# Another order of layer 0's 3040 steps in a two-layer fused kernel

**Trace summary.** One profiled execution on the slowest core, in us unless ns is written; L12 is line 12 of the kernel. 1 busy time (PEld: TensorE's weight loads), 2 busy tenths in 40 slices (PEclk: granted clock), 3 DMA queues, 4 the chain that ended last, 5 costly groups with the idle time before them and its releaser, 6 DMA issues.

```text
span 1884.0 us, 44510 instructions
## 1 busy us (share of the span) xinstructions
PE 1687.3 (90%) x13607; PEld 1022.1 (54%) x13607; DVE 1466.0 (78%) x2770; ACT 1375.2 (73%) x3276; POOL 1403.3 (74%) x1151
## 2 busy tenths in 40 slices
PE   5889899998884879799999989989999999999897
PEld 3566566675673455246446446446455545545555
DVE  4845665757645359899899988989989989988896
ACT  3667666867751656877887887887897887895774
POOL 2433834826816058999899899899899899898996
PEclk9999999999996969899999999999999999999899
DMA  9344364364545652445436436426436446345430
GB/s 290 109 134 110 102 201 102 118 190 97 154 147 123 191 142 64 141 134 130 128 113 165 119 95 168 124 71 174 140 81 163 125 118 157 104 134 139 120 79 23
DMA packets 162137, 245.78 MB, mean 130 GB/s; under 512 B 32712, under 2 KB 107112, under 8 KB 161904
## 3 DMA queue, kind: packets, MB, share of 16 engines
q1 hardware_dynamic: 149616, 226.15, 42.6%
q0 software_dynamic: 12288, 16.79, 4.4%
HBM read 169.39 MB, written 73.47 MB: 129 GB/s over the span
## 4 chain that ended last, share of the span: by engine, by line
PE 32%; POOL 15%; issue 8%; DMA 4%; DVE 3%; SPq 2%; ACT 2%; POOLq 0%; DVEq 0%; ACTq 0%
PE bank L2268 28%; POOL HB L2213 9%; POOL HB L2219 4%; SPq L2144 2%; PE bank L2371 2%; DMA BC<-ssm_scratch 1%; DMA X<-x_scratch 1%; POOL SD L2239 1%; DVE bank L2767 1%; DVE HB L2767 1%; PE bank L2277 1%; DMA dd_scratch<-U 1%; DMA out<-X 1%; POOL U L2246 1%; PE bank L2399 1%
## 5 line engine op out<-in xcount | busy, mean ns | idle before, releaser
L2213 POOL TENSOR_TENSOR HB<-DD,BC 128x512 f32<-128x512 f32 x512 | 643.2, 1282 | 82.3 <-PE bank L2268 61.1
L2559 ACT ACTIVATE bank<-DD,A 128x512 f32<-128x512 f32 x512 | 351.9, 691 | 118.2 <-DVE HB L2772 62.0
L2219 POOL TENSOR_TENSOR HB<-HB,BC 128x512 f32<-128x512 f32 x256 | 324.8, 1282 | 19.5 <-DVE HB L2767 19.4
L2767 DVE TENSOR_TENSOR_SCAN bank<-bank,HB 128x512 f32<-128x512 f32 x256 | 311.5, 1217 | 35.1 <-ACT bank L2559 19.3
L2767 DVE TENSOR_TENSOR_SCAN HB<-bank,HB 128x512 f32<-128x512 f32 x256 | 310.4, 1212 | 20.2 <-POOL HB L2213 16.8
L695 POOL DMA_INDIRECT X<-expert_out_scratch,slot x64 | 115.2, 1800 | 134.4 <-DMA expert_out_scratch<-YS 108.2
L2772 DVE TENSOR_TENSOR HB<-bank,BC 128x512 f32<-128x512 f32 x256 | 175.7, 686 | 14.8
L2268 PE MATMUL bank<-HB,fold 128*32 128x512 f32 x1024 | 141.6, 625 | 32.9 <-POOL HB L2219 16.9
L2371 PEld LDWEIGHTS bank<-ident,PR 128*128 128x128 f32 x768 | 89.7, 144 | 75.7 <-issue 45.6
L2371 PE MATMUL bank<-ident,PR 128*128 128x128 f32 x768 | 116.6, 284 | 11.7 <-ACT PR L2597 10.2
L2268 PE MATMUL bank<-Ka,Qa 64*128 64x128 f32 (+1 forms) x768 | 113.3, 414 | 14.3 <-ACT PT L2493 14.2
(11 more groups left out here) (284 smaller groups left out, 3738.1 us busy)
## 6 DMA issues: line engine op xcount, KB each, us to landing
DD<-dd_scratch SPq DMA_DIRECT2D x512, 128.0 KB, 3.6
ROW<-row_scratch SPq DMA_DIRECT2D x64, 256.0 KB
BC<-ssm_scratch SPq DMA_DIRECT2D x128, 128.0 KB, 5.1
US<-us_scratch SPq DMA_DIRECT2D x32, 512.0 KB, 5.3
XL<-sorted_scratch SPq DMA_DIRECT2D x92, 128.0 KB, 2.6
expert_out_scratch<-YS SPq DMA_DIRECT2D x92, 128.0 KB, 1.8
us_scratch<-U SPq DMA_DIRECT2D x8, 1024.0 KB, 4.2
us_scratch<-SD SPq DMA_DIRECT2D x8, 1024.0 KB, 6.7
```

Source lines behind the costliest of these rows:

```text
L2213: done(pool.tensor_tensor(HB[:, c % HR], du, bc, ALU.mult), "dbu")
L2219: done(pool.tensor_tensor(h, h, bc, ALU.mult), "cg")
L2559: done(act.activation(PD[n % 2][:], delta, ACT.Exp, scale=A[:, k:k + 1]), "dA")
L2767: done(dve.tensor_tensor_scan(h if n % 2 else dA, dA, h, 0.0, ALU.mult, ALU.add), "scan")
```

**Old kernel.**

| | before |
|---|---|
| median of 3 runs | 1887.79 us |
| the profiled execution's own time | 1885.78 us |
| its span | 1884.0 us |
| mean granted TensorE clock | 0.960 |
| TensorE (PE) busy over the span | 1687.3 us, 90% |
| VectorE (DVE) / ScalarE (ACT) / GpSimd (POOL) busy | 78% / 73% / 74% |

**Computes.**

```python
# layer 0, attention, x of 8 x 512 x 256, 16 heads of 16, chunks of 64
q = rmsnorm(x @ Wq); k = rmsnorm(x @ Wk); v = rmsnorm(x @ Wv); g = x @ Wg
gt = jax.nn.log_sigmoid(x @ Wgt) / GATE_NORM
A = jnp.einsum('bhnid,bhnjd->bhnij', q, k) * jnp.where(mask, decay, 0.0)
o_intra = jnp.einsum('bhnij,bhnjd->bhnid', A, v)
kv = jnp.einsum('bhncd,bhnce->bhnde', kd, v)
S_new = jnp.exp(B_n)[..., None] * S + kv_n        # over the chunks, in order
o = rmsnorm(o_intra + o_cross)
return (jax.nn.silu(g) * o) @ Wo
...
# layer 0, experts: two of eight for each token
h = jax.nn.silu(jnp.einsum('etd,edh->eth', xs, w1)) * jnp.einsum('etd,edh->eth', xs, w3)
y = jnp.einsum('eth,ehd->etd', h, w2)
out = y.sum(axis=0)
```

**Modification.** Only the numbers in L0_ORDER are changed. The instructions, their operands, and the rules by which waits and PSUM banks are derived are the same; the semaphore counts and bank numbers that come out of them follow the new order. Every kind of step is touched but few go far: half of them by 12 places or less of 3040, 94% by less than 60. The largest shifts are in the last batch, where the scaled copies of V (`v1`) had numbers 2549 to 2573 and now have 2838 to 2877, behind the loads of the last group's expert tiles. In that last group the first sorting DMA (`sca`) goes from number 2345 to 2310 and the last from 2504 to 2492, the first tile load (`ld`) from 2527 to 2503 and the last from 2768 to 2715, the last expert product (`dn`) from 2865 to 2841, and the last gather (`gad`) from 3006 to 2999. Seven of the 85 rows:

```diff
 L0_ORDER = {
...
-    "x_ld": [0, 19, 42, 233, 412, 888, 1120, 1763],
+    "x_ld": [0, 19, 42, 233, 389, 908, 1119, 1690],
...
-    "su": [55, 249, 358, 911, 1072, 1658, 1824, 2427],
+    "su": [61, 251, 317, 919, 1064, 1665, 1917, 2324],
...
-    "v1": [130, 135, 133, 132, 374, 377, 375, 379, 837, 842, 840, 844, 1075, 1090, 1086, 1079, 1578, 1583, 1582,
-        1580, 1803, 1816, 1813, 1805, 2347, 2352, 2354, 2349, 2549, 2573, 2557, 2553],
+    "v1": [113, 131, 132, 129, 358, 361, 365, 359, 830, 833, 842, 836, 1098, 1101, 1106, 1103, 1593, 1597, 1604,
+        1595, 1866, 1848, 1946, 1915, 2357, 2359, 2368, 2362, 2838, 2862, 2877, 2845],
...
-    "sca": [284, 194, 217, 237, 207, 269, 265, 228, 347, 256, 294, 356, 364, 319, 359, 331, 942, 835, 892, 864, 845,
-        909, 927, 882, 986, 913, 1009, 1025, 1056, 999, 1042, 978, 1668, 1606, 1619, 1574, 1626, 1741, 1655, 1595, 1728,
-        1680, 1747, 1788, 1794, 1777, 1700, 1722, 2437, 2345, 2369, 2380, 2365, 2404, 2390, 2355, 2482, 2442, 2429,
-        2464, 2504, 2446, 2495, 2418],
+    "sca": [284, 182, 217, 191, 200, 259, 238, 228, 321, 250, 275, 347, 356, 331, 352, 308, 922, 821, 835, 867, 849,
+        890, 928, 902, 963, 917, 987, 1034, 1057, 1001, 1019, 980, 1657, 1607, 1556, 1567, 1619, 1727, 1590, 1577, 1685,
+        1628, 1734, 1707, 1768, 1763, 1702, 1718, 2437, 2369, 2310, 2351, 2434, 2391, 2323, 2403, 2465, 2445, 2336,
+        2378, 2454, 2421, 2480, 2492],
...
-    "ld": [382, 392, 400, 397, 386, 395, 415, 417, 436, 440, 420, 451, 470, 494, 487, 501, 526, 532, 534, 546, 578,
-        581, 585, 1084, 1081, 1097, 1091, 1089, 1094, 1114, 1108, 1134, 1157, 1111, 1137, 1162, 1177, 1172, 1213, 1283,
-        1222, 1280, 1237, 1321, 1313, 1324, 1810, 1819, 1822, 1811, 1815, 1812, 1835, 1858, 1861, 1869, 1866, 1843,
-        1896, 1944, 1924, 1964, 2009, 1954, 2029, 2006, 2032, 2017, 2043, 2530, 2536, 2543, 2540, 2527, 2533, 2578,
-        2569, 2581, 2595, 2561, 2574, 2670, 2664, 2614, 2655, 2680, 2650, 2726, 2705, 2768, 2739, 2747],
+    "ld": [381, 376, 372, 383, 391, 387, 444, 405, 410, 440, 422, 452, 475, 483, 508, 493, 517, 540, 526, 546, 580,
+        573, 576, 1084, 1082, 1081, 1089, 1085, 1091, 1159, 1115, 1107, 1186, 1147, 1131, 1218, 1197, 1192, 1249, 1285,
+        1189, 1272, 1252, 1323, 1313, 1336, 1808, 1795, 1797, 1801, 1811, 1804, 1841, 1831, 1839, 1854, 1835, 1827,
+        1929, 1889, 1953, 1981, 2017, 1988, 2040, 2034, 2020, 2013, 2072, 2508, 2510, 2503, 2517, 2522, 2513, 2561,
+        2533, 2537, 2543, 2553, 2540, 2603, 2625, 2649, 2629, 2601, 2617, 2694, 2715, 2702, 2667, 2698],
...
-    "dn": [438, 457, 469, 486, 481, 509, 513, 517, 545, 525, 562, 564, 560, 573, 604, 600, 613, 620, 637, 662, 658,
-        670, 673, 1163, 1158, 1196, 1204, 1211, 1259, 1256, 1248, 1291, 1276, 1327, 1306, 1302, 1349, 1368, 1355, 1394,
-        1391, 1408, 1411, 1423, 1420, 1437, 1923, 1946, 1928, 1983, 1980, 1989, 2001, 2014, 2008, 2028, 2075, 2089,
-        2062, 2086, 2114, 2078, 2102, 2138, 2140, 2139, 2144, 2167, 2181, 2634, 2630, 2646, 2654, 2671, 2688, 2727,
-        2712, 2703, 2771, 2752, 2741, 2780, 2786, 2815, 2798, 2796, 2825, 2833, 2841, 2865, 2849, 2863],
+    "dn": [467, 460, 432, 476, 487, 507, 501, 525, 544, 530, 562, 564, 557, 599, 610, 591, 615, 618, 638, 669, 657,
+        673, 683, 1204, 1162, 1145, 1223, 1199, 1250, 1270, 1255, 1283, 1288, 1327, 1321, 1297, 1355, 1364, 1343, 1397,
+        1394, 1391, 1409, 1405, 1436, 1439, 1901, 1903, 1900, 1969, 1923, 1973, 1980, 1957, 2000, 2006, 2058, 2015,
+        2078, 2080, 2075, 2096, 2111, 2123, 2126, 2137, 2140, 2155, 2168, 2607, 2590, 2587, 2644, 2631, 2627, 2676,
+        2678, 2687, 2739, 2700, 2703, 2751, 2749, 2735, 2766, 2763, 2787, 2791, 2820, 2827, 2841, 2833],
...
-    "gad": [689, 741, 698, 707, 722, 749, 788, 713, 759, 765, 804, 728, 776, 1065, 1033, 799, 1463, 1507, 1482,
-        1472, 1491, 1852, 1820, 1459, 1519, 1541, 1524, 1493, 1802, 1898, 1872, 1833, 2206, 2244, 2230, 2214, 2253,
-        2303, 2519, 2221, 2260, 2267, 2293, 2235, 2276, 2535, 2577, 2511, 2932, 2927, 2907, 2896, 2904, 2985, 2949,
-        2882, 2970, 2965, 2939, 2917, 2955, 3006, 2974, 2979],
+    "gad": [705, 698, 719, 709, 726, 783, 804, 737, 759, 791, 795, 749, 769, 1044, 1006, 773, 1466, 1457, 1492,
+        1476, 1484, 1856, 1779, 1498, 1520, 1536, 1532, 1508, 1742, 1919, 1842, 1799, 2209, 2197, 2224, 2231, 2240,
+        2290, 2519, 2217, 2246, 2284, 2251, 2262, 2274, 2502, 2569, 2494, 2911, 2897, 2885, 2875, 2928, 2966, 2905,
+        2894, 2938, 2942, 2975, 2917, 2948, 2999, 2934, 2956],
...
 }
```

More of the change, by code:

```diff
@@ L87 @@
 L0_ORDER = {
-    "x_ld": [0, 19, 42, 233, 412, 888, 1120, 1763],
-    "bn": [10, 11, 12, 9, 27, 25, 29, 30, 61, 64, 62, 59, 304, 299, 297, 312, 454, 450, 456, 447, 958, 931, 945,
-        1013, 1180, 1188, 1209, 1183, 1823, 1814, 1825, 1842],
-    "agg": [13, 32, 65, 322, 462, 1024, 1269, 1848],
[4 rows of a table removed]
[L96 to L99, removed]
[10 rows of a table removed]
@@ L110 @@
[L110 to L113, removed]
[9 rows of a table removed]
-    "vgc": [56, 73, 48, 76, 169, 183, 226, 267, 393, 678, 716, 731, 852, 889, 934, 994, 1103, 1429, 1456, 1464,
[3 rows of a table removed]
-    "qtc": [98, 120, 166, 208, 188, 282, 289, 321, 726, 806, 858, 878, 871, 1021, 1031, 1023, 1532, 1598, 1634,
[3 rows of a table removed]
@@ L131 @@
-    "ktc": [88, 121, 114, 124, 266, 268, 337, 339, 409, 773, 793, 800, 957, 954, 1044, 1054, 1421, 1592, 1584, 1570,
[40 rows of a table removed]
-    "qst": [119, 143, 185, 199, 290, 293, 301, 343, 738, 887, 898, 890, 955, 981, 996, 1022, 1495, 1552, 1672, 1625,
-        1695, 1753, 1769, 1775, 2277, 2341, 2407, 2415, 2522, 2513, 2539, 2537],
-    "qsc": [126, 146, 192, 206, 300, 298, 307, 349, 742, 897, 905, 902, 960, 988, 1000, 1027, 1497, 1568, 1675,
[11 rows of a table removed]
-    "ogt": [340, 360, 385, 371, 857, 916, 975, 944, 1048, 1369, 1442, 1378, 1599, 1673, 1737, 1699, 1778, 2121,
-        2173, 2172, 2387, 2432, 2496, 2389, 2552, 2885, 2881, 2888, 2935, 2958, 2961, 2997],
@@ L188 @@
-    "ogc": [346, 365, 399, 383, 862, 925, 1007, 947, 1070, 1373, 1447, 1384, 1607, 1677, 1764, 1704, 1826, 2159,
[15 rows of a table removed]
-    "xns": [1063, 1149, 1130, 1192, 1255, 1245, 1284, 1249, 1855, 1974, 1971, 1987, 1984, 2199, 2040, 2044, 2587,
[13 rows of a table removed]
-    "sca": [284, 194, 217, 237, 207, 269, 265, 228, 347, 256, 294, 356, 364, 319, 359, 331, 942, 835, 892, 864, 845,
[53 rows of a table removed]
-    "yst": [445, 464, 479, 497, 490, 518, 522, 529, 555, 537, 567, 575, 572, 583, 611, 609, 622, 631, 644, 671, 666,
[4 rows of a table removed]
-    "gad": [689, 741, 698, 707, 722, 749, 788, 713, 759, 765, 804, 728, 776, 1065, 1033, 799, 1463, 1507, 1482,
[3 rows of a table removed]
+    "x_ld": [0, 19, 42, 233, 389, 908, 1119, 1690],
@@ new lines @@
+    "bn": [11, 9, 12, 10, 30, 27, 25, 29, 59, 58, 60, 63, 293, 279, 283, 310, 430, 424, 428, 431, 977, 955, 975,
+        969, 1217, 1179, 1196, 1228, 1739, 1724, 1741, 1747],
+    "agg": [13, 32, 65, 316, 434, 979, 1234, 1757],
[4 rows of a table added]
+    "xta": [23, 75, 253, 658, 930, 1422, 1810, 2214],
+    "xtv": [22, 56, 261, 650, 964, 1407, 1803, 2138],
+    "sm": [26, 79, 268, 662, 972, 1428, 1816, 2219],
+    "smc": [38, 86, 277, 670, 985, 1434, 1836, 2226],
[10 rows of a table added]
+    "src": [51, 117, 379, 860, 1063, 1571, 1877, 2379],
@@ new lines @@
+    "rst": [53, 122, 394, 862, 1067, 1574, 1881, 2386],
+    "er": [67, 267, 320, 923, 1066, 1675, 1930, 2327],
+    "rld": [57, 62, 83, 87, 137, 172, 225, 272, 414, 730, 712, 777, 876, 884, 932, 1012, 1173, 1463, 1497, 1539,
[9 rows of a table added]
+    "vgc": [78, 72, 48, 64, 181, 160, 236, 273, 416, 682, 727, 722, 850, 888, 948, 1009, 1142, 1427, 1460, 1456,
[3 rows of a table added]
+    "qtc": [97, 123, 171, 167, 156, 298, 296, 337, 716, 816, 872, 869, 865, 1013, 984, 1003, 1525, 1605, 1641, 1663,
[3 rows of a table added]
+    "ktc": [94, 115, 127, 119, 271, 290, 343, 373, 415, 766, 811, 813, 946, 935, 1021, 1070, 1417, 1585, 1601, 1583,
[40 rows of a table added]
@@ new lines @@
+    "qst": [133, 147, 192, 194, 309, 299, 306, 364, 732, 889, 893, 881, 949, 962, 990, 1018, 1444, 1564, 1680, 1634,
+        1692, 1772, 1790, 1781, 2260, 2349, 2410, 2412, 2846, 2831, 2839, 2850],
+    "qsc": [135, 149, 196, 197, 314, 304, 315, 367, 740, 895, 898, 886, 956, 973, 1007, 1032, 1451, 1586, 1682,
[11 rows of a table added]
+    "ogt": [366, 370, 377, 397, 875, 950, 967, 924, 1031, 1410, 1481, 1357, 1555, 1638, 1708, 1684, 1771, 1813,
+        2163, 2184, 2344, 2396, 2452, 2342, 2826, 2854, 2864, 2867, 2941, 2937, 2976, 3003],
@@ new lines @@
+    "ogc": [369, 375, 385, 406, 879, 958, 1004, 927, 1072, 1413, 1487, 1362, 1569, 1645, 1769, 1688, 1824, 2156,
[15 rows of a table added]
+    "xns": [1042, 1097, 1205, 1122, 1164, 1151, 1231, 1235, 1849, 1878, 1819, 1932, 1924, 2175, 2044, 1963, 2570,
[13 rows of a table added]
```

(3 more changed lines are left out.)

**Outcome.** Slower: a run takes 1.8% more time than it did.

The kernel in the new order takes 1918.46 us (median of 9 runs, 1914.37 to 1928.67) against 1885.95 us for the kernel before (10 runs, 1879.53 to 1890.03): a ratio of 1.0179, 95% interval 1.0158 to 1.0200. It is slower by 32 us (1885.95 to 1918.46), where 5 us faster was forecast.

What follows compares the result with a forecast made beforehand. TensorE was taken to set the pace in the first 610 us. 4 us from the last group and 1 us net elsewhere make 5 us: 1888 - 5 = 1883 us, range 1872 to 1893.

Steps and rivals of the forecast that it cites:

- TensorE as the limit: In the first 610 us TensorE sets the pace, busy for 89.62 of the 100 us between 200 and 300 us.
- The waits that an order can close, about 40 us: TensorE's many short order-dependent waits in layer 0: 10.4 us for gates, 6.4 for sorted tiles, 5.4 for scaled values, smaller ones.
- the first 14 us: Start of the kernel, where no order has work for TensorE; this wait was said to stay.
- a barrier of 15 us: Behind the layer's last stretch, 590 to 610 us; it takes 15.0 us, and the layer's end was said to stay mostly.
- the quarter that was to be closed: In the rest of the layer, a quarter of the 40 us of waits closed: 10 us.
- The last group, forecast 4 us won: Last group's tile loads come earlier and the last batch's attention steps fill the time behind them: 4 us won.
- The strongest way to the other side: Layer's end: attention chain behind expert tiles ends after the last gather, 6 us later, 1894 us; slower by over 0.2%: chance 0.23.
- The rest of the layer, forecast 1 us net: Outside the last group, 10 us of waits closed and 9 us newly opened: 1 us net won.
- The clock was named and not priced: An order can win TensorE's waiting, about ten per cent, and what that waiting does to its clock; no size given.

**Why the prediction was wrong.**

**The main cause.** The new order is 32 us slower (1885.95 to 1918.46 us) because in layer 0 TensorE, which sets the pace there and issues in order, more often comes to an input or a PSUM bank that is not ready. It idles 15 us more (103.7 to 118.7 us) and is busy 17 us more (506.5 to 523.3 us) with the same 7044 matmuls; 7 us of that is a higher cost of half clock, and 9 us is matmuls that take longer at full clock, some 4 us of it the first ones behind a stop. Layer 1 takes the same time as before. The loss is not in one wait. With the first 275 of the 3040 steps in the new order no loss was measured (ratio 1.0007, interval 0.9986 to 1.0027), with the first 2308 the ratio was 1.0137, and with the last 732 alone 1.0036; the sum, 1.0173, is the whole change's 1.0179 within the intervals. So some 23 us (1907.69 less 1884.83) belong to steps 276 to 2308 and about 7 us to the last group. In the large part no kind of wait grew by more than 3.5 us over the layer. Some 12 us of it come in between 317 and 403 us of the kernel before, where TensorE now stops 21 times instead of 9. With the first 2308 steps new the same place has 18 stops, and the same two longest ones of 2.6 to 2.9 us. Which steps would have to move back to close them was not tried, so below this level the cause stays open.

**TensorE as the limit: right.** It is busy for 523 of 642 us of layer 0.

**The waits that an order can close, about 40 us: too small.** Without the first 14 us, TensorE's waits of layer 0 before add up to 74.6 us. The prediction also set a barrier of 15 us behind the last 20 us of the layer; that wait of TensorE, from 595.3 to 610.3 us, is the same time and not a further one. The barrier is not in the sum; the 40 us are, as the base of the quarter that was to be closed.

**The last group, forecast 4 us won: wrong in sign.** The prediction said that the last batch's attention steps, moved behind the expert tiles, would fill the time in which tiles are awaited. They were moved out of it. TensorE ran dry at 526.3 us, before the last sorting DMA was issued (529.0 us), and stood for 10.7 us instead of 5.2. With the last 732 steps alone in the new order it stood for 10.5 us. Most of that came back within 35 us, as the moved steps were then at hand; the loss that stayed, 5 to 7 us, is behind the last gather.

**The strongest way to the other side: right in kind and size for its part.** It named the attention chain of the last batch ending after the last gather (the indirect DMA that adds expert outputs to the token rows), for 6 us. Before, the last output product of attention ended at 595.3 us, ahead of the last gather's issue at 597.3; in the new order it ended at 626.2 us, behind the issue at 622.0. Layer 1 began 12.9 us after that issue before and 20.0 us after, 7 us more; with the last 732 steps alone it was 4.8 us more. It is a quarter of the loss at most.

**The rest of the layer, forecast 1 us net: this step failed.** It set 10 us of waits closed against 9 us opened, with nothing to hold the second number down. Some were closed (for the scaled values 5.4 to 0.2 us), but more were opened, and these steps cost some 23 us by the runs. The estimate counted waits as if a new order could not be worse than the old by more than the old one's own waits. It can: among 3040 steps in in-order queues any pair can become a new wait.

**The clock was named and not priced.** The prediction said that waiting acts on the clock and put no term in the sum. By the two traces the term is about 7 of the 32 us: half clock cost 17.2 us before (38.4 us for work that takes 21.2 at full clock) and 24.6 us after (55.0 for 30.4). Two gaps of nearly the same length at 51 us, 4.95 and 5.38 us, were followed by 3.4 and 17.1 us at half clock, and the same group of matmuls took 1.90 and 3.51 us; other traces with the same first steps show 13.7 and 6.8 us there, so that difference is in part chance and not the order's. When 37 products were added in or near the waits of the new order its own matmuls fell from 523.3 to 507.8 us, and when 36 were added in the old order from 506.5 to 497.4 us, so idle time does act on the matmuls of either order. The new order's time stayed at 1918 us, because 18.6 us of the added work did not fall into idle time. How much of the 7 us is a true loss of time is therefore not shown.

**An early lag is not a loss.** With only the first 275 steps new, TensorE was 7.5 us behind at 100 us and 2.8 us ahead at 210 us, as waits of 2.6 and 5.4 us for the vector engine became waits of 3.0 and 0.6 us.

**What to carry to other kernels.**

A schedule of in-order queues is tuned to the durations it was made with; judge a new one by the waits on the pacing engine over the whole stretch, not by the waits of the old one that it might close. Before work is moved out from between a transfer's issue and its use, look whether the engine has anything else to do until it lands. Lay the pacing engine's time out at equal work done and see whether a lag stays before calling it a cost. When busy time rises, compare it with what the same work takes at full clock in either stretch: that the sum over the full clock stretches stayed equal (468.2 and 468.3 us here) does not say that the rise is all the clock's, as less work was left in them.

**What the runs showed of the hardware that was not expected.**

The same steps can be followed by very different stretches at 1.2 GHz: behind the wait at 51 us (5.4, 3.7 and 4.6 us long), whose steps are the same in three of the kernels, TensorE stood at half clock for 17.1 us (new order), 13.7 us (first 275 steps new) and 6.8 us (first 2308 steps new). One trace of each kernel can so differ by some us from the next before any change is counted. The clock's rows begin late: in the traces before and after at 35.5 and 35.8 us, and up to there a window reads 1.00. Yet the matmuls of about 20 to 27 us take half clock lengths there, 3.45 and 3.76 us for two groups that take 1.86 and 1.96 us where only the first 275 steps are new. One 128x512 product in f32 is two matmul instructions in the profile and takes about 0.9 us at full clock; the mean of a row is that of an instruction.
